# A post-norm transformer layer on one core: three score banks, one bank for small jobs, and the token split on GpSimd

## What was changed

The scores take turns on three banks, sum_bank being the third; the small jobs of the attention loop have misc_bank alone. For yT, ScalarE copies the transposed tokens out of PSUM to a new tile yt_raw, and GpSimd makes both parts, yt_hi and yt_lo, from it; VectorE made yt_lo before, and ScalarE yt_hi. The shift comes one slot later, so that it stands a slot behind the output projection, and yT one slot later. The router's matmuls are spread over two slots and come five to six slots later; the gates of a group are transposed in one job, not two. The four sums of input and bias, and the last keys and queries, come sooner. The tile hid lies in the memory of the exponentials.

```diff
-        put(6 + 16 * n, ("add bo", n))
-    for n, job in ((0, ("v", 2)), (1, ("v", 3)), (8, ("k", 3)), (9, ("store", (3, 1))), (13, ("q", 3)), (14, ("store", (3, 0)))):
+        put(5 + 2 * n, ("add bo", n))
+    for n, job in ((0, ("v", 2)), (1, ("v", 3)), (7, ("k", 3)), (8, ("store", (3, 1))), (9, ("q", 3)), (11, ("store", (3, 0)))):
...
-        slot = next(n for n in range(len(slots)) if slots[n].m == 8 * b + 7) + 1
+        slot = next(n for n in range(len(slots)) if slots[n].m == 8 * b + 7) + 2
...
-        for kind, n in (("norm", 2), ("attT", 3), ("wo", 4), ("y", 5), ("yT", 8)):
+        for kind, n in (("norm", 2), ("attT", 3), ("wo", 4), ("y", 5), ("yT", 9)):
             put(first + n, (kind, b))
         if b < NB - 2:
-            put(first + 9, ("router", b))
+            put(first + 14, ("router0", b))
+            put(first + 15, ("router", b))
...
-            banks = ([misc_bank, sum_bank] if n < tail else [misc_bank, max_bank[2]] if n < tail + 3
+            banks = ([misc_bank, sum_bank] if n < first_s else [misc_bank] if n < tail else [misc_bank, max_bank[2]] if n < tail + 3
...
+                if use[0] == "scores":
+                    bank, n_scores = (ring + [sum_bank])[n_scores % 3], n_scores + 1
+                else:
+                    bank, n_units = ring[n_units % 2], n_units + 1
+                ring_of[use], ring_before[use], ring_latest[bank.name] = bank, ring_latest.get(bank.name), use
...
+                    if kind == "yT":
+                        wait_taken(pool, (kind, n))
+                        c = slice(n * S, (n + 1) * S)
+                        chain(pool.tensor_scalar(yt_hi[:, c], yt_raw[:, n % 2, :], 1.0, None, ALU.mult))
+                        pool.tensor_tensor(yt_lo[:, c], yt_raw[:, n % 2, :], yt_hi[:, c].bitcast(F32), ALU.subtract).then_inc(yt_made, 1)
...
                     if kind == "yT":
-                        nc.scalar.copy(yt_hi[:, b * S:(b + 1) * S], misc[:, 0:S]).then_inc(yt_hi_made, 1)
+                        if b >= 2:
+                            act.wait_ge(yt_made, b - 1)
+                        nc.scalar.copy(yt_raw[:, b % 2, :], misc[:, 0:S]).then_inc(misc_act, 1)
...
-                    if kind == "yT":
-                        dve.wait_ge(yt_hi_made, b + 1)
-                        dve.tensor_tensor(yt_lo[:, b * S:(b + 1) * S], misc[:, 0:S],
-                                          yt_hi[:, b * S:(b + 1) * S].bitcast(F32), ALU.subtract).then_inc(misc_dve, 1)
```

More of the change, by code:

```diff
@@ L107, in lay_out_slots @@
         first = 8 * (b + 1)
-        for kind, n in (("norm", 2), ("attT", 3), ("wo", 4), ("y", 5), ("yT", 8)):
+        for kind, n in (("norm", 2), ("attT", 3), ("wo", 4), ("y", 5), ("yT", 9)):
             put(first + n, (kind, b))
         if b < NB - 2:
-            put(first + 9, ("router", b))
+            put(first + 14, ("router0", b))
+            put(first + 15, ("router", b))
         if b % 2:
             for kind, n in route:
-                put(first + 9 + n, (kind, b // 2))
+                put(first + 15 + n, (kind, b // 2))
             if b // 2 < 2:
-                put(first + 22, ("combT", b - 1))
-                put(first + 23, ("combT", b))
-                put(first + 25, ("load gates", b // 2))
+                put(first + 32, ("combT", b // 2))
+                put(first + 34, ("load gates", b // 2))
     for u in range(NUNITS):
@@ L121, in lay_out_slots @@
         put(NHALF + u + 2, ("down", u))
-    for n, job in ((2, ("norm", NB - 1)), (4, ("attT", NB - 1)), (5, ("wo", NB - 1)), (5, ("y", NB - 1)), (8, ("router", NB - 2)),
-                   (9, ("combT", 4)), (10, ("yT", NB - 1)), (10, ("combT", 5)), (11, ("router", NB - 1)), (12, ("load gates", 2)),
-                   (24, ("combT", NB - 2)), (25, ("combT", NB - 1)), (26, ("load gates", 3))):
+    for n, job in ((2, ("norm", NB - 1)), (4, ("attT", NB - 1)), (5, ("wo", NB - 1)), (5, ("y", NB - 1)), (8, ("router0", NB - 2)),
+                   (8, ("router", NB - 2)), (10, ("yT", NB - 1)), (12, ("router0", NB - 1)), (12, ("router", NB - 1)),
+                   (13, ("combT", 2)), (15, ("load gates", 2)), (24, ("combT", 3)), (26, ("load gates", 3))):
         put(NHALF + n, job)
     for kind, n in route:
-        put(NHALF + 11 + n, (kind, NG - 1))
+        put(NHALF + 12 + n, (kind, NG - 1))
     for g in range(NG):
@@ L189, in build_layer @@
         xt = sb("xt", [P, TOK])
+        yt_raw = sb("yt_raw", [P, 2, S])
         qstack = sb("qstack", [P, NT, TOK], F32R)
@@ L234, in build_layer @@
         comb = sb("comb", [P, TPG, NE])
-        comb_t = sb("comb_t", [NE, 2, S])
-        hid = sb("hid", [P, NHB, GT])
+        comb_t = sb("comb_t", [NE, GT])
+        hid = probs_mem[:, 0:NHB * GT].rearrange("p (n t) -> p n t", n=NHB)
         acc_t = xt[:, 0:GT]
@@ L268, in build_layer @@
         dve_chain, pool_chain = sem("dve_chain"), sem("pool_chain")
-        xb_made, stats_made, y_made, yt_hi_made = sem("xb_made"), sem("stats_made"), sem("y_made"), sem("yt_hi_made")
+        xb_made, stats_made, y_made, yt_made = sem("xb_made"), sem("stats_made"), sem("y_made"), sem("yt_made")
         route_dve, route_pool = sem("route_dve"), sem("route_pool")
-        gate_stored = [sem(f"gate_stored{i}") for i in range(2)]
+        gate_stored = sem("gate_stored")
         gates_loaded = [sem(f"gates_loaded{i}") for i in range(2)]
@@ L280, in build_layer @@
         tail = next(n for n, slot in enumerate(slots) if ("unit", 0) in slot.jobs)
+        first_s = next(n for n, slot in enumerate(slots) if slot.s == 0)
         TAKER = {"k": "act", "q": "act", "v": "act", "bo": "dve", "shift": "act", "norm": "dve", "attT": "act", "wo": "dve",
-                 "yT": "dve", "router": "act", "combT": "act", "third": "hid", "finT": "dve"}
+                 "yT": "act", "router": "act", "combT": "act", "third": "hid", "finT": "dve"}
         def taker(u):
@@ L309, in build_layer @@
         staged = [u for u in uses if u[0] in ("q", "k")]
-        ring_uses = []
+        ring_of, ring_before, ring_latest, n_scores, n_units = {}, {}, {}, 0, 0
         for slot in slots:
[L314 to L317, removed]
+            for use in ([("scores", 2 * slot.s), ("scores", 2 * slot.s + 1)] if slot.s is not None else []) + [
+                    job for job in slot.jobs if job[0] == "unit"]:
+                if use[0] == "scores":
[3 more added lines that the diff above has]
+                ring_of[use], ring_before[use], ring_latest[bank.name] = bank, ring_latest.get(bank.name), use
         def s_heads(s):
@@ L324, in m_heads @@
             return (2, 3) if m % 2 == 0 else (0, 1)
-        def ring_of(use):
-            return ring[ring_at[use] % 2]
         def misc_of(u):
@@ L417, in _ @@
                             wait_hid(sp, NE - 1 if n == 2 else last_of(1))
-                        for i in range(2):
-                            sp.wait_ge(gate_stored[i], 16 * (n + 1))
+                        sp.wait_ge(gate_stored, 16 * (n + 1))
                         src = gate_dram.rearrange("(o g) e t -> o g (e t)", o=1)[:, n, :]
@@ L425, in _ @@
                         wait_taken(sp, (kind, n))
-                        sp.dma_start(gate_dram[n // 2, :, n % 2 * S:(n % 2 + 1) * S], comb_t[:, n % 2, :]).then_inc(
-                            gate_stored[n % 2], 16)
+                        sp.dma_start(gate_dram[n, :, :], comb_t[:, :]).then_inc(gate_stored, 16)
                     if kind == "norm2":
@@ L543, in _ @@
                         if n:
-                            pool.wait_ge(misc_made, made["combT", 2 * n - 1])
+                            pool.wait_ge(misc_made, made["combT", n - 1])
                         pool.tensor_tensor(comb[:, :, :], picked[:, :, :], mask[:, :, :], ALU.add).then_inc(route_pool, 1)
@@ L568, in _ @@
                         act.wait_ge(scores_made, 2 * s + r + 1)
-                        nc.scalar.activation(probs[:, i % 2, s_heads(s)[r], :], ring_of(("scores", 2 * s + r))[:, :],
+                        nc.scalar.activation(probs[:, i % 2, s_heads(s)[r], :], ring_of["scores", 2 * s + r][:, :],
                                              ACT.Exp, scale=SCALE).then_inc(probs_made, 1)
@@ L578, in _ @@
                 for kind, b in slot.jobs:
-                    if TAKER.get(kind) == "act" or kind == "yT":
+                    if TAKER.get(kind) == "act":
                         act.wait_ge(misc_made, made[kind, b])
@@ L632, in _ @@
                     if kind == "combT":
-                        if b >= 2:
-                            act.wait_ge(gate_stored[b % 2], 16 * (b // 2))
-                        nc.scalar.copy(comb_t[:, b % 2, :], misc[0:NE, 0:S]).then_inc(misc_act, 1)
+                        if b:
+                            act.wait_ge(gate_stored, 16 * b)
+                        nc.scalar.copy(comb_t[:, :], misc[0:NE, :]).then_inc(misc_act, 1)
                     if kind == "unit":
@@ L639, in _ @@
```

(41 more changed lines are left out.)

## The computation

```python
Q, K, V = (proj(Wq, bq), proj(Wk, bk), proj(Wv, bv))
attn = softmax(einsum('bhqd,bhkd->bhqk', Q, K) * scale)
att = einsum('bhqk,bhkd->bhqd', attn, V) @ Wo + bo
x = layernorm(x + att)
shared = (silu(x @ sw1) * (x @ sw3)) @ sw2
s = sigmoid(x @ router_w.T)          # the 2 best of s + router_bias
gates = s_sel / (sum(s_sel) + 1e-9)
h = gelu(einsum('nd,edh->neh', x, ew1))
routed = sum over e of gate * (h @ ew2)
out = layernorm(x + shared + routed)
```

## Baseline

| | us |
|---|---|
| time, median of 2 runs | 229.76 (227.53 to 231.99) |
| time of the profiled execution | 229.36 |
| its span on the core | 227.5 |
| TensorE busy (modelled ends) | 206.6 |
| VectorE busy | 156.0 |
| ScalarE busy | 137.9 |
| GpSimd busy | 107.8 |

### One profiled run, no edit

The page is one execution under the profiler, slowest core; times in us unless marked ns, Lnnn a source line. Parts: engine busy times, 40 slices in busy tenths (PEclk is TensorE's granted clock), DMA queues, the critical chain, the costliest instruction groups (busy, mean ns, idle before and its releaser), DMA issues.

```text
span 227.5 us, 4500 instructions
## 1 busy us (share of the span) xinstructions
PE 206.6 (91%) x1538; PEld 118.9 (52%) x1538; DVE 156.0 (69%) x333; ACT 137.9 (61%) x280; POOL 107.8 (47%) x208
## 2 busy tenths in 40 slices
PE   7998999898899989899899998899998999999970
PEld 7764564354454545545454543566664455655520
DVE  6678888688789999989993131653557654556654
ACT  2799687778758877787878877235332533534330
POOL 8788892104508499593956266243004702020203
PEclk9999999999889999999999999999999999999997
DMA  5381563485400000027000440000180010541011
GB/s 153 99 265 25 140 196 94 102 269 177 106 14 9 0 6 4 9 49 327 6 3 6 190 186 0 3 1 0 37 334 0 3 48 1 186 184 46 3 46 46
DMA packets 10422, 19.19 MB, mean 84 GB/s; under 512 B 1952, under 2 KB 7008, under 8 KB 9760
## 3 DMA queue, kind: packets, MB, share of 16 engines
q1 hardware_dynamic: 8976, 17.06, 22.8%
q10 hardware_dynamic: 1040, 1.05, 1.4%
q0 software_dynamic: 384, 0.79, 1.3%
HBM read 12.80 MB, written 1.11 MB: 61 GB/s over the span
## 4 chain that ended last, share of the span: by engine, by line
PE 67%; DVE 16%; ACT 8%; issue 4%; POOL 2%; ACTq 1%; POOLq 0%; DVEq 0%
PE ring L799 13%; PE pv_bank L825 10%; PE max_bank L960 9%; DVE top L671 6%; PE sum_bank L960 4%; ACT probs_mem L569 3%; PE ring L781 3%; PE ring L779 3%; PE ring L780 3%; PE max_bank L808 3%; PE pv_bank L833 2%; DVE hid L749 2%; PE misc_bank L881 1%; ACT xt L644 1%; PE misc_bank L779 1%
## 5 line engine op out<-in xcount | busy, mean ns | idle before, releaser
L671 DVE TENSOR_REDUCE top<-max_bank 128x2 f32<-128x512 f32 x128 | 81.0, 682 | 9.1 <-PE max_bank L808 8.9
L569 ACT ACTIVATE probs_mem<-ring 128x512 f32<-128x512 f32 x128 | 70.0, 596 | 20.4 <-PE ring L799 18.6
L799 PE MATMUL ring<-qstack,kstack 32*128 32x256 f32 x256 | 45.1, 329 | 5.9 <-ACT probs_mem L569 4.5
L808 PE MATMUL max_bank<-kstack,qstack 32*128 32x256 f32 x256 | 43.6, 331 | 0.7 <-DVE top L671 0.4
L799 PEld LDWEIGHTS ring<-qstack,kstack 32*128 32x128 f32 x256 | 28.8, 185 | 25.8 <-ACT probs_mem L569 16.0
L825 PE MATMUL pv_bank<-probs_mem,v 128*18 128x256 f32 x512 | 40.8, 391 | 0.4 <-ACT probs_mem L569 0.4
L749 DVE TENSOR_TENSOR hid<-xt,gates_mem 128x512 f32<-128x512 f32 x32 | 22.5, 704 | 24.0 <-ACT xt L644 23.9
L644 ACT ACTIVATE xt<-ring 128x512 f32<-128x512 f32 x32 | 19.1, 598 | 32.3 <-PE ring L781 32.3
L960 PE MATMUL max_bank<-hid,wf 128*128 128x512 f32 x60 | 32.0, 614 | 1.7 <-DVE hid L749 1.3
L779 PE MATMUL ring<-yt_hi,wf_lo 128*128 128x512 f32 x40 | 31.3, 783 | 0.0
L808 PEld LDWEIGHTS max_bank<-kstack,qstack 32*128 32x128 f32 x256 | 27.6, 184 | 6.0 <-POOL kstack L474 1.8
(11 more groups left out here) (191 smaller groups left out, 331.8 us busy)
## 6 DMA issues: line engine op xcount, KB each, us to landing
gates_mem<-gate_scratch SPq DMA_DIRECT2D x4, 2048.0 KB, 7.8
kstack<-gates_mem SPq DMA_DIRECT2D x36, 64.0 KB, 2.7
qstack<-gates_mem SPq DMA_DIRECT2D x24, 64.0 KB, 2.1
wf<-w_ffn_dram SPq DMA_DIRECT2D x1, 1408.0 KB, 7.1
xs<-x_dram SPq DMA_DIRECT2D x4, 256.0 KB, 5.3
xt<-x_t_dram SPq DMA_DIRECT2D x3, 256.0 KB, 4.0
qstack<-gates_mem POOLq DMA_DIRECT2D x12, 64.0 KB, 2.6
out_dram<-xs SPq DMA_DIRECT2D x3, 256.0 KB, 2.3
```

What stands on the lines that cost most here:

```text
L569: nc.scalar.activation(probs[:, i % 2, s_heads(s)[r], :], ring_of(("scores", 2 * s + r))[:, :], ACT.Exp, scale=SCALE).then_inc(probs_made, 1)
L671: dve.tensor_reduce(top[:, m_heads(m)[r], t, :], max_bank[(2 * m + r) % NMAX][:, :].rearrange("p (h k) -> p h k", h=2), AX.X, ALU.max).the ...
L799: ins = mm(ring_of(("scores", 2 * s + r))[:, kt * S:(kt + 1) * S], kstack[rows, t, k:k + P], qstack[rows, t, b * S:(b + 1) * S], start=Tru ...
L808: ins = mm(max_bank[(2 * m + r) % NMAX][:, qt * S:(qt + 1) * S], qstack[rows, t, q:q + P], kstack[rows, t, b * S:(b + 1) * S], start=True, ...
```

## Measured

Change in run time: +1.6%.

The changed kernel takes 234.32 us (median of 11 runs, 232.1 to 238.5) against 230.2 us of before (10 runs): the ratio is 1.0165, 95% interval 1.0109 to 1.0221, so it is slower by 1.7%, and whether by more than 2% stays open. The ratio goes by the executions within 1.5% of each kernel's fastest, so it differs a little from the ratio of the two medians. The profiled execution of the changed kernel took 237.19 us with a span of 235.3 us, one of its longer ones; the mean granted clock of TensorE was 0.911 there and 0.929 to 0.940 in the executions that were compared, against 0.987 in the profiled execution of the kernel before (0.986 to 0.995 in its executions beside the experiments).

What follows compares the result with a forecast made beforehand. VectorE was taken to pace the attention loop; 5 us from freeing it, 1 to 2 from the third score bank and perhaps 1 from sooner jobs made about 7 us, so 222.5 us, 8 times in 10 between 216 and 229.

Steps and rivals of the forecast that it cites:

- VectorE sets the pace; freeing it gives 0.9 us a batch, 5 us in all: Attention loop: VectorE loses the yt_lo subtraction, 0.43 us, and half its idle time; 0.9 us a batch over six batches.
- Most of the third bank's gain is slack while VectorE limits: Handover between scores and exponentials: a third score bank gains mostly slack, but 1 to 2 us in the last dozen slots.
- The sooner queries and bias sums may give 1 us: Attention loop: doing these jobs sooner frees GpSimd ahead of a batch's y, worth perhaps 1 us.
- GpSimd has room for the two new passes: Attention loop: GpSimd, busy 13.30 and 13.98 of each 20 us, can take the two added passes; no cost counted.
- The tail should only start sooner: Feed-forward tail after the attention loop: it starts sooner and is otherwise unchanged; no gain of its own counted.
- The strongest way to the other side: Single bank for small jobs: two stalls of TensorE a batch, 0.9 us each, cost 14 us, giving 236; chance of slower 0.08.

## Looking back

### Why the prediction was wrong

The forecast was 222.5 us, faster by some 7 us; measured was 234.32 us, slower by 1.7%.

**The main cause.** TensorE's granted clock. In the changed kernel's profiled execution it stood at half, 1.2 GHz, for most of 94 to 98, 108 to 118 and 125 to 149 us; the kernel before had one such stretch of four microseconds in its loop, 61 to 65. With 44 matmuls of the row maxima added in the last eleven slots of the loop, and nothing else altered, the clock was 0.973 to 0.995 in all four executions (0.911 to 0.940 without them) and the kernel took 227.66 us, 0.987 of before. This is the run with the clock held in what follows. Batch by batch, from the third to the seventh, the changed kernel's trace shows intervals of 14.09, 17.15, 15.59 and 19.92 us, the run with the clock held 13.13, 14.66, 12.21 and 14.72: a difference of 12.0 us between the two profiled executions, 6.7 us by the medians. Of the 12.0 us, 8.6 lie after batch 5, where, but for the last 2 us of the second fall, the added matmuls act. The other 3.4 lie before it, where the two programs are the same, so there it was chance that one execution lost the clock and the other did not. With the clock held the loop led the old one by 4.4 us at batch 7 (140.02 against 144.42); without, it was 7.3 behind.

**The step that failed** is a term that the prediction put at nothing: it worked out the loop's time from durations measured at the full clock, and took it for granted that the rebuilt loop would have them too. The profile of the kernel before gave a hint, a dip of the clock at 61 us, and the prediction passed over it.

**The sum was too large as well.** With the clock held the change is worth some 2 to 3 us, not 7: 2.6 us by the medians (227.66 against 230.25 for the kernel before beside it), and about 2 at nearly the same clock (225.22 us at 0.995 against 227.30 and 227.45 at 0.994). Term by term:

**"VectorE sets the pace; freeing it gives 0.9 us a batch, 5 us in all."** Much too large. With VectorE's pass put back and all else as changed, a batch took 13.30 us in place of 13.04 (batch 1 to 2, full clock): 0.26 us. From batch 1 to batch 5, with the clock held, the loop took 53.90 us, against 54.51 in the old one (with 2.3 us at half clock in it): four batches gained 0.6 us in sum, not 3.6. VectorE was busy 18.53 us of 20 in the stretch from 66 to 86 us, against 19.02 before.

**"Most of the third bank's gain is slack while VectorE limits."** It was the larger term there. With the banks of before (two for scores, two for small jobs) and all else as changed a batch took 13.52 us in place of 13.05, in the stretch where VectorE reduces maxima, and the loop reached batch 5 at 116.74 us, no sooner than the old kernel at 116.70. With the new banks it got there at 113.09, both at the full clock up to that point. TensorE's weight loads waited 16.0 us for the exponentials before, and 4.4 us (ring and sum_bank together) with the new banks and the clock held. For the last dozen slots the forecast was 1 to 2 us: with the clock held, 12.21 us in place of 13.22 from batch 5 to 6, and 14.72 in place of 14.50 from batch 6 to 7, so 0.8 us in sum, with the added matmuls in it.

**"The sooner queries and bias sums may give 1 us."** From batch 0 to batch 1 the loop went from 15.5 us (46.72 to 62.19) to 12.3 us (46.59 to 58.91), which is most of what the change gained. But with the banks of before it reached batch 1 only at 61.51 us, so of the lead of 3.3 us there (58.91 against 62.19) at most 0.7 us is left for all that is not the banks; no run separates the sooner jobs.

**"GpSimd has room for the two new passes."** Not everywhere. With the clock held, VectorE stood 1.08 us for GpSimd's part of the gates at the start of batch 4 to 5, after GpSimd had made a token split, a layer norm and the routing one behind the other; that interval took 14.66 us against 13.36 before. No run tests this by itself.

```profile
98.80 0.19 DVE L736 TENSOR_REDUCE den<-picked 128x4 f32<-128x32 f32 x1 [1.08 <-POOL picked L540]
```

**"The tail should only start sooner."** Right about the tail itself: 83.1 us from batch 7's mark to the end before, 83.5 in the changed kernel, which started it later.

**The strongest way to the other side** was to be the single bank for small jobs, with 236 us. The time came near, for another reason: with that bank, its waits and GpSimd's passes all in place and the clock held the kernel took 227.66 us, and with two banks for small jobs again (and two for scores) it took 239.78 us. With the token parts back on VectorE it took 230.0 us at a clock of 0.962 and 234.35 and 234.83 us at 0.931 and 0.934, so GpSimd's passes are not what the loss hangs on either.

**What brings the clock down is not settled.** The late, split router has a share in it, but not a fixed one. With all routers together and sooner the changed kernel had one low stretch of 7 us and a median of 229.33 us, yet one of its four executions fell to 0.929 and 237.22 us. With the late router alone in the old kernel seven of ten executions kept a clock of 0.971 to 0.995, and three fell to 0.941, 0.918 and 0.872 (235.15, 239.98 and 247.62 us). Moving only batch 4's router left the long fall at 124 us and 235.86 us; between that router and the fall TensorE had the same jobs as in the run with all routers sooner, and the clock fell in one and not in the other. What the chip measures before it lowers the clock was not found.

The Trainium skill's page "TensorE: Matmul & The Clock Gate" says in "Part 1: The HAM clock gate" that a monitor of TensorE's activity switches the clock between two levels, half and full, and that activity releases the throttle. The two levels agree with the windows here (0.50 and 1.00). Busy time as the profile counts it is not enough for the release here: with full-array matmuls added between the scores, TensorE was busy 64 us of 64 (106 to 170 us) and the clock stayed at 0.50.

### What to carry to other kernels

When a loop is rebuilt, look at the row of the granted clock before any wait: in the trace of before for dips, in the trace after for new ones, and compare paces only in stretches, and times only in executions, at the same clock. A loss can be tested for the clock by adding harmless work that is of the loop's own kind and runs beside it (here 6.7 us faster with 44 matmuls more); work of another kind can go with the contrary (60 full-array matmuls more, 285.37 us). A sum made of durations at the full clock should carry a chance that the new loop does not keep it.

### What was not expected of the hardware

- A longer busy time of TensorE did not keep its clock: 60 added matmuls of 128 rows and 256 columns, alone between matmuls of 32 rows, left it at 0.50 from 106 to 170 us and the kernel took 51 us longer (285.37 against 234.32), while 44 added matmuls of 32 rows that run beside the scores went with a clock of 0.973 to 0.995.
- The falls are not a fixed property of the program: one and the same kernel (the router sooner, the maxima kept going) ran at 0.990 to 0.992 in 225.77 to 226.37 us and at 0.980 to 0.983 in 228.86 to 228.95 us; another (the old kernel with the late router) at 0.995 in 230.31 us and at 0.872 in 247.62 us.
- At the half clock the last stretch of the loop did not recover by itself in 24 us of uninterrupted TensorE work (125 to 149 us); it came back at 149 us, 2.6 us after the tail's first matmuls of 512 columns (146.4 us). That these brought it back was not tested: at 97.8 and 118.2 us it had come back inside the loop, without any.
